# The second half's routing is moved from before the expert quads to between the first of them, and only w1 is copied

**Profile.** How to read it: one execution, slowest core, us unless ns; L and a number is a source line. 1 busy time by engine, 2 the same in 40 slices (tenths; PEclk the granted TensorE clock), 3 DMA queues, 4 the chain that set the end, 5 groups by cost and what they waited for, 6 DMA issues and landing times.

```text
span 352.3 us, 8278 instructions
## 1 busy us (share of the span) xinstructions
PE 267.2 (76%) x2819; PEld 224.6 (64%) x2819; DVE 243.1 (69%) x658; ACT 208.5 (59%) x486; POOL 99.9 (28%) x96
## 2 busy tenths in 40 slices
PE   3959684877838186449999999879898889880885
PEld 3928364766415063239889888778787788870764
DVE  1890854669799997867987795815476755732895
ACT  3859843667017284347789787444757657541674
POOL 2008057233006352221213223205123211004760
PEclk9976996555565576858999999978999989995899
DMA  7997333332002111231354444325545443232552
GB/s 208 350 225 277 121 120 121 123 121 99 0 0 77 56 59 56 70 141 31 104 142 126 115 123 131 80 71 148 163 114 128 113 135 86 68 83 77 150 168 75
DMA packets 43343, 40.99 MB, mean 116 GB/s; under 512 B 26804, under 2 KB 38160, under 8 KB 42664
## 3 DMA queue, kind: packets, MB, share of 16 engines
q1 hardware_dynamic: 39976, 29.97, 29.0%
q0 software_dynamic: 3168, 10.50, 9.6%
q10 hardware_dynamic: 160, 0.01, 0.0%
HBM read 20.52 MB, written 19.95 MB: 115 GB/s over the span
## 4 chain that ended last, share of the span: by engine, by line
PE 44%; DVE 26%; issue 9%; DMA 8%; ACT 7%; SPq 3%; POOL 2%; DVEq 0%; ACTq 0%; POOLq 0%
PE banks L990 12%; PE banks L977 7%; PE banks L978 6%; DMA w_raw<-in_L_ffn_w 6%; DVE tok L1260 4%; PE banks L944 4%; PE banks L886 3%; PE banks L1008 3%; DVE xs L1353 3%; PE banks L775 2%; DVE tok L1257 2%; POOL xs L1435 2%; DVE xs L1346 2%; PE banks L894 1%; DVE work L1332 1%
## 5 line engine op out<-in xcount | busy, mean ns | idle before, releaser
L1429 POOL DMA_INDIRECT sorted_x<-xs,addr x32 | 34.8, 1087 | 98.6 <-ACT xs L602 97.1
L1342 DVE SCALAR_TENSOR_TENSOR power<-banks,fold 128x500 f32<-128x500 f32 (+1 forms) x50 | 33.0, 660 | 42.8 <-ACT fold L638 34.8
L1435 POOL DMA_INDIRECT xs<-sorted_y,back x32 | 32.3, 1011 | 87.2 <-DMA sorted_y<-filt 47.0
L990 PE MATMUL banks<-w_all,power 128*125 x388 | 53.6, 282 | 1.5 <-ACT enh L645 1.1
L990 PEld LDWEIGHTS banks<-w_all,power 128*125 128x125 f32 x388 | 48.0, 195 | 4.0 <-issue 2.8
L602 ACT CAST xs<-banks 128x384 f16<-128x384 f32 x64 | 27.5, 448 | 38.5 <-PE banks L886 38.3
L653 ACT CAST xs<-xs 64x320 f16<-64x320 f32 x64 | 29.2, 456 | 29.7 <-DVE xs L1346 15.2
L1332 DVE COPY work<-w_all 128x512 uint16 (+1 forms) x194 | 39.4, 264 | 8.1 <-issue 7.6
L977 PE MATMUL banks<-shared,work 128*128 128x125 f16 x291 | 40.4, 227 | 3.5 <-ACT shared L630 2.3
L978 PE MATMUL banks<-shared,work 128*128 128x125 f16 x291 | 40.2, 224 | 0.0
L886 PE MATMUL banks<-shared,tok 128*64 128x131 f16 x320 | 24.6, 281 | 19.2 <-DVE tok L1260 18.4
(11 more groups left out here) (190 smaller groups left out, 566.7 us busy)
## 6 DMA issues: line engine op xcount, KB each, us to landing
sorted_x<-zeros SPq DMA_DIRECT2D x2, 3125.0 KB
w_raw<-sorted_x SPq DMA_DIRECT2D x24, 250.0 KB
sorted_y<-filt SPq DMA_DIRECT2D x24, 125.0 KB
sorted_y<-enh SPq DMA_DIRECT2D x24, 125.0 KB
w_raw<-in_L_ffn_w SPq DMA_DIRECT2D x5, 512.0 KB, 16.2
xs<-in_x SPq DMA_DIRECT2D x8, 256.0 KB, 5.6
out<-cen_sq SPq DMA_DIRECT2D x8, 256.0 KB, 2.9
shared<-in_t_fwd SPq DMA_DIRECT2D x1, 1024.0 KB, 8.3
```

Of the source, the lines that this page charges most:

```text
L990: last = nc.tensor.matmul(y_bank(q)[0:BW, b * C:(b + 1) * C], hid[:, q % RING, b * BW:(b + 1) * BW], of_expert(experts[(q % NQ % 2) * QUAD ...
L1342: nc.vector.scalar_tensor_tensor(hid[:, q % RING, 0:w], bank[2 + q % 2][:, 0:w], HSCALE / WSCALE, gated[:, q % 2, 0:w], ALU.mult, ALU.mult ...
L1429: nc.gpsimd.indirect_dma_start(out=sorted_x[k].rearrange("(g s) c -> g (s c)", s=GRP), out_offset=bass.IndirectOffsetOnAxis(ap=addr[:, k, ...
L1435: nc.gpsimd.indirect_dma_start(out=yl[m % YL_RING].rearrange("g s c -> g (s c)"), out_offset=None, in_=sorted_y[k].rearrange("(g s) c -> g ...
```

**Starting point.**

| | before |
|---|---|
| median of 3 runs | 355.48 us (354.71 to 358.17) |
| the profiled execution | 354.44 us, its span 352.3 us |
| TensorE matmuls busy | 267.2 us, 76% |
| VectorE busy | 243.1 us, 69% |
| ScalarE busy | 208.5 us, 59% |
| GpSimd busy | 99.9 us, 28% |
| mean granted TensorE clock | 0.83 |
| the chain that ended last | TensorE 44%, VectorE 26%, issue 9%, DMA 8%, ScalarE 7% |

**Task.**

```python
x = x + conv(ln_c(x))          # 1x1 in, 32x32 FFT, gain per bin, inverse FFT, 1x1 out, residual
t = to_tokens(x)               # 8 images x 1024 pixels = 8192 tokens of 64 channels
z = ln_t(t)
logits = z @ gate_w + gate_b   # 16 experts
top_probs, top_idx = top_k(softmax(logits), 2)
dispatch = sum(one_hot(top_idx, 16) * normalised(top_probs)[..., None], -2)
h1 = einsum('bsd,edh->bseh', z, w1); h2 = einsum('bsd,edh->bseh', z, w2)   # 64 -> 128
expert_out = einsum('bseh,eho->bseo', silu(h1) * h2, w3)                   # 128 -> 64
out = from_tokens(t + einsum('bseo,bse->bso', expert_out, dispatch))
```

**Change tried.** Half 1's `route`, its counts, ranks, places, owners and weights, and its first two pairs leave the stretch before the first quad. `route(1)` and the counts now stand behind the first two fetches, the places after product 0, the addresses after product 1, the experts and weights after product 2, the owners after product 3. All 16 pairs of half 1 are sorted among quads 5 to 20, one to each. The banks of PSUM are given anew, with half 1's counts and places in the free part of the bank of the quads' results. The expert numbers of octet 0 are loaded two pairs before half 0's sort ends, and the last even quad's successor octet (the first of half 1) is transposed one quad earlier. VectorE copies w1's two parts only (256 of 512 columns) in half 0 too, and half 0's w2 matmuls read `w_all` at register addresses, as half 1's did. The zeroing of `y_parts` goes from GpSimd to VectorE, behind the first product of half 1. The third result is no longer stored among half 1's quads.

```diff
@@ -74,16 +74,17 @@
 ROW = 2 * C + 3
 ROW_STRIDE = 2 * C + 4
 MEANS_BANK, MISC_BANK, SORT_PAIR, HOTT_BANKS, Y_BANK, XT_BANK = 4, 3, 2, (6, 7), 6, 7
-PAST_AFTER, OWNERS_AFTER, ROUTE_AFTER = 4, 8, 7
-COUNTS_AFTER, RANKS_AFTER, PLACES_AFTER = 12, 13, 14
-UPFRONT, SORT_STEPS = 2, 19
+PAST_AFTER, OWNERS_AFTER, MEANS_AFTER = 4, 8, 6
+SORT_START, SORT_STEPS = 5, 16
+LOCAL_BANK, STEP_BANK, ADDR_BANK, OWNER_BANK = (0, 4), (1, 5), (2, 4), (3, 5)
+SIZES_AT = 8
 EARLY_BASE = 3
 XG_RING, YS_RING, YL_RING = 4, 8, 6
 SPLIT_RING = 3
 ACC_BANKS = (4, 5)
 RET_START, RET_STEPS, BACK_LAG = 4, 18, 2
 RESULT_LAG = 3
-STORE_AFTER = {13: 0, 17: 1, 21: 2}
+STORE_AFTER = {13: 0, 17: 1}
 SLOT_GROUPS = SLOT_BLOCKS * GBLK
 EXPERT = 4 * HID + 2 * C
@@ -378,8 +379,21 @@
 
         def sorts_in(i):
 
-            left = HP - UPFRONT
-            return range(HP + UPFRONT + left * i // SORT_STEPS, HP + UPFRONT + left * (i + 1) // SORT_STEPS) if i < SORT_STEPS else range(0)
+            j = i - SORT_START
+            return range(HP + HP * j // SORT_STEPS, HP + HP * (j + 1) // SORT_STEPS) if 0 <= j < SORT_STEPS else range(0)
+
+        def octet_after(q):
+
+            k, i = q // NQ, q % NQ
+            if i == NQ - 2 and k + 1 < HALVES:
+                return OCTETS * (k + 1)
+            if k < HALVES and i % 2 == 0 and i < NQ - 1:
+                return OCTETS * k + i // 2 + 1
+            return None
+
+        def misc_of(k):
+
+            return bank[MISC_BANK] if k == 0 else bank[Y_BANK][:, BLK // 2:]
 
         def rows_in(a):
@@ -609,13 +623,10 @@
             load_table(ACT.Exp)
             gap_exponential(0)
             act.wait_ge(wsplit, 3)
-            for n in range(HP + UPFRONT):
+            for n in range(HP):
                 for a in range(2):
                     sorted_out(n, a)
                 hott_out(n, bank[HOTT_BANKS[n % 2]])
-                if n == COUNTS_AFTER:
-                    gap_exponential(1)
-                    load_table(ACT.Silu)
 
             def tokens_out(n):
@@ -665,6 +676,8 @@
                     result((m - RESULT_LAG + 1) // BP - 1)
 
             tokens_out(0)
+            gap_exponential(1)
+            load_table(ACT.Silu)
             for q in range(HALVES * NQ + 1):
                 k, i = q // NQ, q % NQ
                 if k < HALVES:
@@ -676,8 +689,8 @@
                     sorted_out(n, 0)
                 for before in downs_in(q):
                     y_out(before)
-                if k < HALVES and i % 2 == 0 and OCTETS * k + i // 2 + 1 < HALVES * OCTETS:
-                    tokens_out(OCTETS * k + i // 2 + 1)
+                if octet_after(q) is not None:
+                    tokens_out(octet_after(q))
                 for n in sorts_in(q):
                     sorted_out(n, 1)
                 if k == 1:
@@ -822,53 +835,57 @@
                 at = base + (first - EC * c + EC * (CHUNKS - 1)) * HT
                 return perm[:, at:at + count * HT]
 
-            misc = bank[MISC_BANK]
-
             def counted(k):
 
                 return [groups[:, k, c:c + 1].to_broadcast([P, P]) for c in range(CHUNKS)]
 
             def counts_for(k):
 
+                misc, local_bank = misc_of(k), bank[LOCAL_BANK[k]]
                 pe.wait_ge(chosen_done, k + 1)
                 if k:
-                    pe.wait_ge(owner_done, k)
+                    pe.wait_ge(wcol_done, 2 * HP * k)
+                    pe.wait_ge(hott_done, HP * k)
                 for c in range(CHUNKS):
                     for j in range(2):
                         last = nc.tensor.matmul(misc[:, c:c + 1], chosen[:, k, j, EC * c:EC * (c + 1), :].rearrange("p e t -> p (e t)"), ones[:, 0:1],
                                                 start=(j == 0), stop=(j == 1))
...
                 last.then_inc(local_ps, 1)
                 for c in range(CHUNKS):
-                    nc.tensor.matmul(bank[1], counted(k)[c], window(LOCAL_AT, c, 1, E), start=(c == 0), stop=(c == CHUNKS - 1))
+                    nc.tensor.matmul(step_bank, counted(k)[c], window(LOCAL_AT, c, 1, E), start=(c == 0), stop=(c == CHUNKS - 1))
 
             def places_for(k):
 
...
@@ -913,22 +930,25 @@
             counts_for(0)
             ranks_for(0)
             places_for(0)
+            regs = [[nc.tensor.alloc_register(f"owner{s}_{b}") for b in range(OCT)] for s in range(3)]
+
+            def owners(n):
+
+                k, o = n // OCTETS, n % OCTETS
+                used = regs[n % 3][0:blocks_of(o)]
+                pe.wait_ge(owner_done, k + 1)
+                nc.tensor.load(used, owner[0:1, k, o * OCT:o * OCT + len(used)])
+                return [nc.tensor.snap(r, min_val=0, max_val=E - 1) for r in used]
+
+            experts = {}
             for n in range(HP):
                 if n == PAST_AFTER:
                     owners_for(0)
-                if n == COUNTS_AFTER:
-                    counts_for(1)
-                if n == RANKS_AFTER:
-                    ranks_for(1)
-                if n == PLACES_AFTER:
-                    places_for(1)
-                for a in range(2):
-                    sort_pair(n, a)
-                turn_first(n)
-            owners_for(1)
-            pe.wait_ge(mean_parts_done, 1)
-            nc.tensor.transpose(bank[0].bitcast(F16)[:, 0:P], mean_parts[:, :, :].rearrange("p a t -> p (a t)"), ident16[:, :]).then_inc(mean_rows_ps, 1)
-            for n in range(HP, HP + UPFRONT):
+                if n == MEANS_AFTER:
+                    pe.wait_ge(mean_parts_done, 1)
+                    nc.tensor.transpose(bank[0].bitcast(F16)[:, 0:P], mean_parts[:, :, :].rearrange("p a t -> p (a t)"), ident16[:, :]).then_inc(mean_rows_ps, 1)
+                if n == HP - 2:
+                    experts[0] = owners(0)
                 for a in range(2):
                     sort_pair(n, a)
                 turn_first(n)
@@ -944,22 +964,13 @@
                     last = nc.tensor.transpose(bank[XT_BANK].bitcast(F16)[:, r * apart:r * apart + w], xg[0:w, n % XG_RING, r * P:(r + 1) * P], ident16[0:w, 0:w])
                 last.then_inc(xt_ps, 1)
 
-            regs = [[nc.tensor.alloc_register(f"owner{s}_{b}") for b in range(OCT)] for s in range(3)]
-
-            def owners(n):
-
-                k, o = n // OCTETS, n % OCTETS
-                used = regs[n % 3][0:blocks_of(o)]
-                nc.tensor.load(used, owner[0:1, k, o * OCT:o * OCT + len(used)])
-                return [nc.tensor.snap(r, min_val=0, max_val=E - 1) for r in used]
-
             def of_expert(e, a, width):
 
                 return w_all[:, bass.ds(e, 1), a * HID:a * HID + width].rearrange("p o n -> p (o n)")
 
             def up_weights(k, i, b, a, experts):
 
-                if k == 0 or a < 2:
+                if a < 2:
                     return fetched_w[:, ((NQ * k + i) % FETCH_RING) * QUAD + b, a * HID:(a + 1) * HID].bitcast(F16)
                 return of_expert(experts[(i % 2) * QUAD + b], a, HID).bitcast(F16)
 
@@ -1009,16 +1020,23 @@
                 last.then_inc(back_ps, 1)
 
             pe.wait_ge(mean_rows_done, 2)
-            pe.wait_ge(owner_done, HALVES)
             pe.wait_ge(wsplit, 3)
-            pe.wait_ge(hott_done, HP + UPFRONT)
-            experts = {0: owners(0)}
+            pe.wait_ge(hott_done, HP)
             transpose_tokens(0)
+            counts_for(1)
             for q in range(HALVES * NQ + 1):
                 k, i = q // NQ, q % NQ
                 n = OCTETS * k + i // 2
                 if k < HALVES:
                     up(k, i, experts[n])
+                if q == 0:
+                    ranks_for(1)
+                if q == 1:
+                    places_for(1)
+                if q == 2:
+                    pe.wait_ge(misc_taken, HALVES)
+                if q == 3:
+                    owners_for(1)
                 if q >= 1:
                     for t in sorts_in(q - 1):
                         turn_later(t, 1 + (q + 1) // 2)
@@ -1026,10 +1044,11 @@
                     sort_pair(t, 0)
                 for before in downs_in(q):
                     down(before, experts[OCTETS * (before // NQ) + before % NQ // 2])
-                if k < HALVES and i % 2 == 0 and n + 1 < HALVES * OCTETS:
-                    experts[n + 1] = owners(n + 1)
-                    pe.wait_ge(hott_done, HP + UPFRONT + sum(len(sorts_in(j)) for j in range(q)))
-                    transpose_tokens(n + 1)
+                if octet_after(q) is not None:
+                    later = octet_after(q)
+                    experts[later] = owners(later)
+                    pe.wait_ge(hott_done, HP + sum(len(sorts_in(j)) for j in range(q)))
+                    transpose_tokens(later)
                 for t in sorts_in(q):
                     sort_pair(t, 1)
                 if k == 1:
@@ -1203,8 +1222,10 @@
 
             def of_choice(out, table, k):
 
-                step(nc.vector.tensor_tensor(picked, table.rearrange("p (e t) -> p e t", e=E).unsqueeze(1).to_broadcast([P, 2, E, HT]),
```

(79 more changed lines are left out.)

21 lines of the change are left out of this document (7 added, 14 removed).

**Predicted.** The prediction took VectorE as the bound up to the first matmul of an expert, then TensorE. Its terms, 20 - 12 - 2 - 1.5 + 1 + 2 = 7.5 us saved, gave 348 us, between 342 and 354.

**Effect.** Faster: a run takes 3.0% less time than it did.

The changed kernel takes 344.17 us (median of 10 runs, 341.15 to 347.35), the kernel before in the same session 355.1 us: a ratio of 0.9699, with a 95% interval of 0.9651 to 0.9748. It is 10.7 us faster. In the profiled execution the span falls from 352.3 to 341.6 us.

What follows compares the result with a forecast made beforehand.

Steps and rivals of the forecast that it cites:

- The first quad 20 us earlier: Before the first quad: VectorE ends half 0's pairs at about 127 us, first transposes at about 136, 20 us earlier.
- 12 us given back by the routing between the first five quads: Products 0 to 4: about 12 us of routing between them, VectorE and TensorE waiting for each other, 12 us lost.
- 2 us for two more pairs among the quads: Among the quads: two more pairs sorted there at 1.1 us of TensorE each, 2 us lost.
- A net 1 us for the memset moved to VectorE: VectorE's copies lose contention with GpSimd's memset: 2 us back, less about 1 for the memset on VectorE.
- the copies of w1 alone: Copies of w1 alone are shorter, but VectorE is not the limit there; no term in the sum.
- No cost of register addresses: Matmuls at register addresses should cost nothing on TensorE, following each other as closely as the others, as in half 1.
- 2 us at the boundary of the halves: Between half 0's last product and its successor, 4.7 us: transposing the next octet one quad earlier takes about 2 us away.
- small waits and the clock: In the broken stretch: small waits and a lower clock cost 1 to 2 us, entered as 1.5.
- The way to a slower kernel: Early quads wait for routing, TensorE at half clock: first nine quads lose 2.5 us more each, 360 us; slower, chance 0.09.

**Why the prediction was right, and where its terms were off.**

**The main cause.** The change is 10.7 us faster (ratio 0.9699, interval 0.9651 to 0.9748) because half 0's last pairs, its last scatter and the load of its first tokens no longer stand behind work of half 1, so that TensorE starts on the experts earlier. TensorE's busy time did not change (267.2 us in both); what went away is its idle time. A quad's product on VectorE marks how far a kernel is. The first stands at 140.4 us and not at 160.1; of these 19.7 us, 13.6 are left at product 5, 8.6 at product 24, the last of half 0, and 12.3 at product 28. Behind that this profiled execution lost 2.1 us at a lower granted clock (0.93 against 0.98 from product 28 to product 49).

**What makes up the gain, by runs.** The kernel before, with only its two early pairs of half 1 sorted among the quads, was 6.0 us faster than before (interval 3.6 to 8.4; 3.4 us by the spans of the traces). With the first octet of half 1 also transposed one quad earlier it was 7.0 us faster. The changed kernel with all of half 1's routing put back ahead of the first quad took 0.9692 of before, as long as the change itself within what the runs resolve, though its first product was at 151.2 us and not at 140.4. So to keep half 1 out of the way of half 0's last pairs and first tokens is what pays. To run the routing among the quads, which the prediction priced at 12 us given back, is not needed for the measured time.

The last third of the gain (0.9802 to 0.9692) was read from the traces and not run alone. In the kernel before, TensorE did half 0's last three pairs between 138.9 and 143.8 us, behind half 1's ranks and places, though VectorE had their one-hots ready at 134.8. Other parts of the change were never undone by themselves either: that the pairs of half 1 begin only at quad 5, and that the third result is not stored among half 1's quads. The stretch behind the last product is 38.2 us in the changed kernel and 38.8 in the kernel before, so the stored result can be worth 0.5 us there.

**The first quad 20 us earlier: right.** The prediction took the first transposes of tokens to 136 us, and they came at 136.19. The reason was right in kind. The last scatter and the load of the first tokens take some 6 us (6.3 in the chain of one kernel), and VectorE can do half 1's route in that time. With route alone put back into the middle of the sort, VectorE idled 8.56 us in just that place, the first product came 7.3 us later, and the kernel took 4.8 us more (0.9834, interval 0.9758 to 0.9910). With route in the sort, and half 1's places while the tokens were under way, nothing was lost (0.9692). So the time of the scatter and the load has to be filled, and either part of the routing filled it.

**12 us given back by the routing between the first five quads: right in kind, too large.** From product 0 to product 5 the quads took 20.3 us. The prediction set them against a pace of 2.3 us, 11.5 us for five, by which 8.8 were given back. But the kernel before took 14.1 us for the same five, with three pairs of half 1 among them and a granted clock of 0.85, so against it only 6.1 us were given back. VectorE was indeed the limit: it was busy for 19.2 of the 20.3 us. The prediction had let VectorE and TensorE wait for each other in turn, and that did not happen; TensorE did the small matmuls under VectorE's work. With the routing ahead of the quads instead, the same five took 12.9 us, after a first product 10.8 us later.

**2 us for two more pairs among the quads: the price was right, the count behind product 5 was not.** Products 5 to 24 took 59.3 us and not 54.3. Of the 16 pairs in this stretch two are the former early ones, and three stood among the first five quads before, so it has five more than before, at 1.0 us each where the prediction had 1.1 us of TensorE. TensorE was 97% busy there. This is why a first quad that starts 19.7 us earlier cannot bring 19.7 us.

**A net 1 us for the memset moved to VectorE: not found.** The stall is there: with the memset on GpSimd a copy on VectorE takes 1.18 us and not 0.22. But the run with the memset put back on GpSimd took 0.9681 of before, as long as the changed kernel, and in its trace product 24 had made up for the stall. The timed runs alone would not show 1 us. The prediction booked a stall of VectorE as time, in a stretch that TensorE limits. It did not make this error with the copies of w1 alone, and with all four parts copied again the kernel took 0.9636, not slower.

**No cost of register addresses: right.** TensorE's busy time is as before, and so is the 0.056 us from one matmul of a quad to the next. A few of the matmuls that read `w_all` stand 0.13 us apart, which is 0.3 us in all of half 0.

**2 us at the boundary of the halves: about right.** The transposes that were moved stood behind product 24 and now stand in front of it, so the boundary is counted from product 23 here. From there to product 28 it was 15.9 us before and 14.2 after, 1.7 us less. With this octet alone late again it took 16.2 us, 2.0 more, and the timed runs gave 1.0 us (0.9728 against 0.9699, intervals that meet). What the prediction did not have is the granted clock. With the octet late it was at 1.2 GHz for nearly 7 us at the boundary, in all three kernels of that kind. With it early it was there for about 3.5 us in the changed kernel's trace, and not at all in five others, which took 12.3 to 13.4 us. Such falls also come and go later in the second half from one trace to the next (products 28 to 49 took 69.0 to 72.8 us in the changed kernel and its variants) and hide differences of this size. Whether a part of what is won at the boundary is lost to them as a rule is left open.

**The sum.** 348 us was forecast and 344.2 came, inside 342 to 354. Up to product 24 the prediction gave back 12 us for the routing, 2 for the pairs and 1.5 for small waits and the clock, less 1 for the contention, 14.5 in all. The traces have 11.2 (6.2 from the first transposes to product 5, and 5.0 from there to product 24). Of these about 2 us are the moved transposes, which the prediction counts at the boundary, so it gave back some 5 us too much. Against that it had nothing for the 2.1 us of clock in the second half of this execution. So the start, the direction and the price of a pair were right, and the total is as near as it is partly because these two errors go against each other. Two of the terms also divide what was given back in the wrong places: 12 and 2 where it was 6.2 and 5.0.

The way to a slower kernel, quads that wait at every step with TensorE at half clock, did not come about: the granted clock was 0.90 from the first transposes to product 5, against 0.85 in the corresponding stretch before. The 360 us given for it do not follow from its own numbers either: nine quads at 2.5 us are 22.5 us, and on top of 348 this is 370.

**What to carry to other kernels.**

Where a scatter, its landing and a load stand between two stages, find what the other engines can do in that time, and put nothing of the next batch in front of the last work of this one on an engine that works in order: two pairs of the next half ahead of the first tokens cost 3.4 to 6 us here. Count a stall only where its engine is the limit; two of the smaller parts of this change remove work or stalls of VectorE that the trace shows and the time does not. When work is moved across the mark from which a stretch is counted, count from a mark ahead of it: the boundary seemed to gain 3.7 us from product 24 and gained 1.7 from product 23. A large part of a rewrite's gain can lie in a constant: try the smallest edit that takes the same wait away before the large one.

**What the runs showed of the hardware.**

A gap of TensorE at the boundary cost more than its length. With the first octet of half 1 transposed late, TensorE was busy for 1.70 of 3 us, then the granted clock fell to 0.50, which is 1.2 GHz, and stayed there for nearly 7 us, though TensorE was fully busy for all but the first of them. The matmuls of a quad then stood 0.105 us apart, not 0.056. With ten transposes moved one quad forward the clock fell for about 3.5 us in two traces and not at all in five. The same kind of gap had both outcomes: 0.48 us busy in 1 us shortly before a fall in the changed kernel, and 0.50 in 1 us with no fall with the memset on GpSimd. These traces give no rule for when it falls.
